# First attention of an eight-image hybrid kernel: values turned with V stationary, denominators summed by GpSimd

## The chip, the cores and the metric

One Trainium2 chip, one core of it. The metric is the time of one execution on the device in microseconds; the median of several executions counts. Engines are named as the profile names them: PE is TensorE's matmul (PEld its weight loads), DVE is VectorE, ACT is ScalarE, POOL is GpSimd, SP is SyncE.

## What is computed

Eight images of 48 x 48 tokens and 128 channels pass through a scan layer, a first attention, a second one in windows, a feed-forward layer, a third attention and a layer of experts. The change lies in the first attention alone:

```python
def _L1_conv_ref(x, Wb, Wc, Wd, gamma):
    b, h, w, c = x.shape                      # 8, 48, 48, 128
    n = h * w                                 # 2304 tokens
    xf = x.reshape(b, n, c)
    q = jnp.einsum('bnc,cd->bnd', xf, Wb)     # 16 channels
    k = jnp.einsum('bnc,cd->bnd', xf, Wc)
    v = jnp.einsum('bnc,cd->bnd', xf, Wd)     # 128 channels
    scores = jnp.einsum('bnd,bmd->bnm', q, k)
    attn = jax.nn.softmax(scores, axis=-1)
    out = jnp.einsum('bnm,bmc->bnc', attn, v).reshape(b, h, w, c)
    return gamma * out + x
```

## The kernel before

A loop over the images runs one stage after another, and each stage ends in a barrier of all engines (`stage`, `all_engine_barrier`). The first attention is `l1_attention`. An image has 18 tiles of 128 tokens (`NT`). The tokens stay in SBUF (`k.X`), and the stage first builds `Q` and `K` (bf16 terms, 96 rows) and `V` (f32, one tile of 128 keys x 128 channels per key tile, with a column of ones behind each). Then come 90 **steps** (`NQ`): five **units** of query tiles (`SEQ`: first the unit with two tiles, then four units with four) times 18 key tiles.

In a step TensorE multiplies one key tile with the unit's queries (L948), which gives scores with keys on the partitions and up to 512 queries in a row; ScalarE takes the exp into one of three slots of `pr` (L996); and one step later TensorE multiplies the exps with the values (L958). There the exps are the stationary operand, 128 queries at a time, and V with its column of ones moves, 129 columns: so a unit's result has queries on the partitions, and the softmax's denominator stands in column 128. VectorE then adds the unit to `k.X` in `add`: a reciprocal, a product with gamma, and one scaled addition per query tile (L1026 to L1029). It does so in the third step of the next unit.

The softmax needs row maxima ahead of the exps. They are found a unit ahead: 24 **pieces** a unit (score matmuls of 384 keys, L928, and a VectorE maximum each, L1038), spread over the first 15 steps of the unit before. After the last piece VectorE forms the maxima of the unit (L1045) and splits them into three bf16 terms (`max_rows`, L843 to L845: three casts and two subtractions in a chain), TensorE **turns** them into rows (L935), ScalarE copies them (L990), and SyncE moves them into the last rows of `Q` (L896), where the score matmul subtracts them.

The order of pieces, turns and steps is written out by the generator `events()`, which every engine walks; each engine works its list in order. TensorE waits before a score for the exp two steps back, before a value matmul for its exp, before a piece for the maximum two pieces back, and before a turn for the split maxima. GpSimd has no work in this stage.

## Time and profile before

| | us |
|---|---|
| timed runs | 9936.14, 9962.65, 9964.27 (median 9962.65) |
| profiled execution | 9933.83, of which 9932.1 are its span |
| PE busy | 7573.5 (76%) |
| PE weight loads busy | 3659.1 (37%) |
| DVE busy | 6666.4 (67%) |
| ACT busy | 4574.4 (46%) |
| POOL busy | 2943.2 (30%) |
| value matmuls L958, 5184 records | 706.2 busy, 277 ns a record |
| score matmuls L948, 720 | 263.1 busy |
| pieces L928, 864 | 262.0 busy |
| maxima of the pieces L1038, 864 | 449.6 busy |
| exps L996, 720 | 399.0 busy |

The busy shares are means over stages with different limits, so a stage is read from windows of time and from its timeline. An f32 matmul leaves two records, each with a weight load; the end of a matmul record is modelled and includes a drain that overlaps the next one, so what a matmul occupies is read from the distance of starts. A timeline row names how long the engine was idle before it and who ended that.

### The profile page before, as it was taken

How to read it: one execution, taken by the hardware profiler on the slowest of the kernel's cores; microseconds unless marked ns; L12 is line 12 of the kernel's file. 1: busy time of each engine (PE TensorE's matmuls, PEld its weight loads, DVE VectorE, ACT ScalarE, POOL GpSimd, SP SyncE). 2: the span in 40 equal slices, each digit the busy share in tenths (PEclk: the TensorE clock that was granted, in tenths of full speed). 3: DMA queues.
4: the chain of work that ended last, by engine and by line, in shares of the span. 5: the costliest groups of instructions: out<-in, count | busy, mean ns of one | idle time of the engine just before them, and what ended most of it. 6: DMA issues, size and time to landing. Idle time of an engine off the chain costs nothing. (4 is left out here: it accounts for less than half of the span.)

```text
span 9932.1 us, 119201 instructions
## 1 busy us (share of the span) xinstructions
PE 7573.5 (76%) x42302; PEld 3659.1 (37%) x42302; DVE 6666.4 (67%) x12455; ACT 4574.4 (46%) x7374; POOL 2943.2 (30%) x2091
## 2 busy tenths in 40 slices
PE   5787778797787967877786977879678777869574
PEld 2352235422353223523354223532235232532353
DVE  5867686585956777576866858667775868668213
ACT  3543544354543635435544545436454355435321
POOL 4700164002801056001730028010560027300332
PEclk9987899888997989978998889879899789988897
DMA  2010000100010000100001000100001000010125
GB/s 90 1 49 1 12 19 1 49 1 20 10 31 19 1 30 1 50 1 15 15 1 49 1 26 1 44 7 1 24 1 49 1 12 10 1 49 1 31 59 185
DMA packets 144629, 240.38 MB, mean 24 GB/s; under 512 B 38379, under 2 KB 109974, under 8 KB 137464
## 3 DMA queue, kind: packets, MB, share of 16 engines
q1 hardware_dynamic: 108944, 199.01, 7.1%
q0 software_dynamic: 16512, 24.07, 0.8%
q10 hardware_dynamic: 18560, 9.44, 0.3%
q8 instruction: 346, 5.67, 0.2%
q14 instruction: 267, 2.19, 0.1%
HBM read 136.31 MB, written 122.79 MB: 26 GB/s over the span
## 5 line engine op out<-in xcount | busy, mean ns | idle before, releaser
L1735 DVE TENSOR_REDUCE l_attention_mx<-bank 128x1 f32<-128x512 f32 (+3 forms) x2880 | 1746.7, 657 | 489.5 <-PE bank L1585 245.8
L1678 ACT ACTIVATE l_attention_pr<-bank 128x1024 f32<-128x1024 f32 (+3 forms) x1856 | 1402.6, 798 | 902.6 <-PE bank L1599 894.9
L720 POOL TENSOR_TENSOR l_scan_hc<-l_scan_state,l_scan_cbc 128x960 f32<-128x960 f32 (+1 forms) x640 | 1357.0, 2136 | 141.0 <-DVE l_scan_state L697 133.5
L628 PE MATMUL bank<-l_scan_hc,cf 128*128 128x480 f32 (+1 forms) x2560 | 1137.4, 564 | 16.5 <-POOL l_scan_hc L720 16.5
L1582 PE MATMUL bank<-l_attention_K,l_attention_Q 48*128 48x512 f16 (+3 forms) x3200 | 1077.9, 400 | 86.4 <-DVE l_attention_mx L1735 64.7
L697 DVE TENSOR_TENSOR_SCAN l_scan_state<-bank,l_scan_end,l_scan_u 128x480 f32<-128x480 f32 (+1 forms) x1024 | 1119.2, 1145 | 7.1 <-ACT bank L665 7.1
L1701 POOL TENSOR_SCALAR_AFFINE_SELECT l_attention_pr<-l_attention_pr 128x256 f32<-128x256 f32 x576 | 232.9, 408 | 2581.5 <-ACT l_attention_pr L1678 2577.0
L1599 PE MATMUL bank<-l_attention_Q,l_attention_K 51*128 51x512 f16 (+3 forms) x3712 | 784.0, 344 | 63.4 <-DMA l_attention_Q<-l_attention_rows 35.8
L1613 PE MATMUL bank<-l_attention_pr,l_attention_V 128*32 128x512 f32 (+3 forms) x7424 | 814.6, 513 | 0.0
L644 ACT ACTIVATE l_scan_cbc<-bank 128x480 f32<-128x480 f32 (+1 forms) x640 | 354.7, 554 | 816.6 <-POOL l_scan_hc L720 624.8
L958 PEld LDWEIGHTS bank<-l_attention_V,l_attention_pr 128*128 128x128 f32 x5184 | 691.9, 194 | 54.8 <-ACT l_attention_pr L996 3.2
L958 PE MATMUL bank<-l_attention_V,l_attention_pr 128*128 128x129 f32 x5184 | 706.2, 277 | 0.0
L1038 DVE TENSOR_REDUCE l_attention_mx<-bank 128x1 f32<-128x384 f32 x864 | 449.6, 554 | 321.0 <-PE bank L928 318.6
L665 ACT ACTIVATE bank<-dt,A 128x960 f32<-128x960 f32 (+1 forms) x640 | 658.1, 1028 | 0.0
L1582 PEld LDWEIGHTS bank<-l_attention_K,l_attention_Q 48*128 48x128 f16 x3200 | 266.0, 96 | 1020.5 <-DVE l_attention_mx L1735 804.5
L628 PEld LDWEIGHTS bank<-l_scan_hc,cf 128*128 128x128 f32 x2560 | 492.5, 195 | 379.0 <-issue 256.7
L996 ACT ACTIVATE l_attention_pr<-bank 128x512 f32<-128x512 f32 (+1 forms) x720 | 399.0, 554 | 484.1 <-PE bank L948 482.7
L680 DVE TENSOR_TENSOR l_scan_u<-xc,bank 128x960 f32<-128x960 f32 (+1 forms) x432 | 470.3, 1089 | 194.8 <-PE bank L610 194.8
L1261 POOL TENSOR_TENSOR X<-X,l_attention_A 128x2304 f32<-128x2304 f32 x8 | 40.3, 5033 | 1837.2 <-DVE l_attention_nmp L845 1837.2
L710 POOL TENSOR_TENSOR l_scan_u<-xc,l_scan_bb 128x960 f32<-128x960 f32 (+1 forms) x208 | 446.1, 2145 | 447.1 <-ACT l_scan_bb L649 447.1
L610 PE MATMUL bank<-D,cb 96*128 96x480 bf16 (+1 forms) x640 | 242.9, 379 | 332.6 <-DVE l_scan_u L680 224.7
L1315 DVE TENSOR_REDUCE l_attention_mx<-bank 128x2 f32<-128x512 f32 (+1 forms) x432 | 353.8, 865 | 180.6 <-PE bank L1169 180.6
(355 smaller groups left out, 12337.9 us busy)
## 6 DMA issues: line engine op xcount, KB each, us to landing
dram_parts<-l_attention_hl SPq DMA_DIRECT2D x64, 576.0 KB, 10.8
l_attention_Q<-dram_parts SPq DMA_DIRECT2D x48, 576.0 KB, 7.3
l_attention_K<-dram_parts SPq DMA_DIRECT2D x48, 576.0 KB, 7.9
dram_y<-dram_zero SPq DMA_DIRECT2D x16, 1152.0 KB, 8.0
l_combine_y<-dram_y SPq DMA_DIRECT2D x8, 2304.0 KB, 17.0
dram_buf<-A SPq DMA_DIRECT2D x10, 1188.0 KB, 13.9
l_expert_xe<-dram_buf SPq DMA_DIRECT2D x48, 247.5 KB, 3.1
X<-in_x SPq DMA_DIRECT2D x16, 576.0 KB, 8.3
```

Of the source, the lines that this page charges most:

```text
L628: ins = nc.tensor.matmul(o, k.cst("ident"), hc[:, q % LAG, h, 0:w], start=False, stop=n == DS - 1)
L665: nc.scalar.activation(decay[:, s % FREE, :, 0:w], m.dt[:, :, t0:t0 + w], ACT.Exp, scale=k.A[:, n:n + 1]).then_inc(z.a_rdy, 1)
L680: nc.vector.tensor_tensor(u[:, s % RU, :, 0:w], m.xc[:, :, t0:t0 + w], mid(bank[:, 4, 0:w], NH2), ALU.mult).then_inc(z.u_rdy, 1)
L697: ins = nc.vector.tensor_tensor_scan(state[:, s % LONG, h, 0:w], decay[:, s % FREE, h, 0:w], u[:, s % RU, h, 0:w], end[:, n, h:h + 1] if c ...
L720: nc.gpsimd.tensor_tensor(hc[:, s % LAG, :, 0:w], state[:, s % LONG, :, 0:w], mid(cbc[:, s % RING, 0:w], NH2), ALU.mult).then_inc(z.hc_rdy, 1)
L958: ins = nc.tensor.matmul(bank[:, 4 + 2 * (i % 2) + j // 2, 256 * (j % 2):256 * (j % 2) + C + 1], pr[:, (q - 1) % 3, j * P:(j + 1) * P], V[ ...
L1038: nc.vector.tensor_reduce(mx[:, j, c:c + 1], bank[:, 2 + q % 2, 0:PW], AX.X, ALU.max).then_inc(z.mx, 1)
L1582: ins = nc.tensor.matmul(bank[:, b, a * n * P:(a + 1) * n * P], Q[at:at + ROWS, r, j * P:(j + 1) * P], K[at:at + ROWS, r, m0 * P:(m0 + n) ...
L1599: ins = nc.tensor.matmul(bank[:, 2 * (e % 2) + a, c0:c0 + w], K[at:at + ROWS + 3, g * NP + hp, mt * P:(mt + 1) * P], Q[at:at + ROWS + 3, g ...
L1613: ins = nc.tensor.matmul(bank[32 * h:32 * h + 32, 7, c0:c0 + w], V[:, mt, g * GL + h, :], pr[:, (GL * s + h) % RING, c0:c0 + w], start=mt ...
L1678: nc.scalar.activation(pr[:, at:at + 2, c0:c0 + w], bank[:, 2 * (e % 2):2 * (e % 2) + 2, c0:c0 + w], ACT.Exp).then_inc(z.p_rdy, 1)
L1735: nc.vector.tensor_reduce(mx[:, units[u][0], h0:h0 + 2 * nh - 1:2, j, m0 // GN], bank[:, first_bank((what, x)), 0:nh * n * P].rearrange("p ...
```

## The change

The roles in the value matmul are exchanged. V is the stationary operand and the exps move, 512 queries at once, so a unit's result has channels on the partitions and queries in the row, in one PSUM bank. V loses its column of ones. The denominators are formed elsewhere: GpSimd adds the exps of all 18 key tiles of a unit in SBUF (`acc`, 17 additions of up to 128 x 512, each waiting for the one before), and one matmul with a matrix of ones (`final`) sums over the partitions and leaves each query's denominator on every partition. ScalarE takes its reciprocal as exp(-ln) (`reciprocals`), VectorE multiplies (`normalise`), TensorE turns the unit back with four transposes (`back`), and VectorE adds gamma times the result to `k.X` in one instruction (`add`). For unit i these steps lie in unit i+1: `final` after the value matmul of key tile 5, `reciprocals` after the exp of step 7, `normalise` in step 8, `back` after the value matmul of key tile 9, `add` in step 11. For the last unit they come at the end of the stage. The ring of exps grows from three slots to nine, and an exp waits until both the value matmul and GpSimd are done with its slot.

```diff
+        RING = 9
...
-        V = t("V1", [P, NT, C + 4])
+        V = t("V1", [P, NT, C])
...
-        pr = t("pr", [P, 3, 512])
-        rd = t("rd", [P, 8])
+        pr, acc = t("pr", [P, RING, 512]), t("acc", [P, 2, 512])
+        rd, ot = t("rd", [P, 512]), t("ot", [P, 2, 512])
+        ones = t("ones1", [P, P])
...
+        SUMS = NT - 1
+        FINAL, BACK = 5, 9
...
+        def summed(q):
+
+            i, mt = divmod(q, NT)
+            return i * SUMS + max(mt, 1)
...
+            def final(i):
+                n = SEQ[i][1] * P
+                pe.wait_ge(z.acc, SUMS * (i + 1))
+                nc.tensor.matmul(bank[:, 6 + i % 2, 0:n], ones[:], acc[:, i % 2, 0:n], start=True, stop=True).then_inc(z.den_ps, 1)
+
+            def back(i):
+                pe.wait_ge(z.ot_rdy, i + 1)
+                for j in range(SEQ[i][1]):
+                    ins = nc.tensor.transpose(bank[:, 4 + i % 2, j * P:(j + 1) * P], ot[:, i % 2, j * P:(j + 1) * P], k.cst("ident"))
+                ins.then_inc(z.back_ps, 1)
...
-                        j0, n = SEQ[i]
+                        n = SEQ[i][1] * P
                         pe.wait_ge(z.p_rdy, q)
                         if mt == 0 and i >= 2:
                             pe.wait_ge(z.out_rdy, i - 1)
-                        for j in range(n):
-
-                            ins = nc.tensor.matmul(bank[:, 4 + 2 * (i % 2) + j // 2, 256 * (j % 2):256 * (j % 2) + C + 1],
-                                                   pr[:, (q - 1) % 3, j * P:(j + 1) * P], V[:, mt, 0:C + 1],
-                                                   start=mt == 0 and j % 2 == 0, stop=mt == NT - 1, skip_group_check=True)
+                        p = pr[:, (q - 1) % RING, 0:n]
+                        ins = nc.tensor.matmul(bank[:, 4 + i % 2, 0:n], V[:, mt, :], p, start=mt == 0, stop=mt == NT - 1)
                         ins.then_inc(z.pv, 1)
+                        if i and mt == FINAL:
+                            final(i - 1)
+                        if i and mt == BACK:
+                            back(i - 1)
+            final(NG - 1)
+            back(NG - 1)
...
+            def reciprocals(i):
+                n = SEQ[i][1] * P
+                act.wait_ge(z.den_ps, i + 1)
+                if i:
+                    act.wait_ge(z.ot_rdy, i)
+                nc.scalar.activation(rd[:, 0:n], bank[:, 6 + i % 2, 0:n], ACT.Ln).then_inc(z.ln_rdy, 1)
+                act.wait_ge(z.ln_rdy, i + 1)
+                nc.scalar.activation(rd[:, 0:n], rd[:, 0:n], ACT.Exp, scale=-1.0).then_inc(z.rden, 1)
...
-                    if q >= 3:
-                        act.wait_ge(z.pv, q - 2)
-                    nc.scalar.activation(pr[:, q % 3, 0:n], bank[:, q % 2, 0:n], ACT.Exp).then_inc(z.p_rdy, 1)
+                    if q >= RING:
+                        act.wait_ge(z.pv, q - RING + 1)
+                        act.wait_ge(z.acc, summed(q - RING))
+                    nc.scalar.activation(pr[:, q % RING, 0:n], bank[:, q % 2, 0:n], ACT.Exp).then_inc(z.p_rdy, 1)
+                    if q > NT and q % NT == FINAL + 2:
+                        reciprocals(q // NT - 1)
+            reciprocals(NG - 1)
...
+        @block.gpsimd
+        def _(pool):
+            for i, (j0, n) in enumerate(SEQ):
+                a = acc[:, i % 2, 0:n * P]
+                if i >= 2:
+                    pool.wait_ge(z.den_ps, i - 1)
+                for mt in range(1, NT):
+                    q = i * NT + mt
+                    pool.wait_ge(z.p_rdy, q + 1)
+                    if mt > 1:
+                        pool.wait_ge(z.acc, summed(q) - 1)
+                    nc.gpsimd.tensor_tensor(a, pr[:, (q - 1) % RING, 0:n * P] if mt == 1 else a, pr[:, q % RING, 0:n * P],
+                                            ALU.add).then_inc(z.acc, 1)
...
+            def normalise(i):
+                n = SEQ[i][1] * P
+                dve.wait_ge(z.rden, i + 1)
+                dve.wait_ge(z.pv, NT * (i + 1))
+                if i >= 2:
+                    dve.wait_ge(z.back_ps, i - 1)
+                nc.vector.tensor_tensor(ot[:, i % 2, 0:n], bank[:, 4 + i % 2, 0:n], rd[:, 0:n], ALU.mult).then_inc(z.ot_rdy, 1)
...
             def add(i):
                 j0, n = SEQ[i]
-                dve.wait_ge(z.pv, NT * (i + 1))
-                acc = bank[:, 4 + 2 * (i % 2):6 + 2 * (i % 2), :].rearrange("p b (j c) -> p (b j) c", c=256)
-                link(nc.vector.reciprocal(rd[:, 0:n], acc[:, 0:n, C]))
-                link(nc.vector.tensor_scalar(rd[:, 4:4 + n], rd[:, 0:n], k.c_gamma, None, ALU.mult))
-                for j in range(n):
-                    ins = nc.vector.scalar_tensor_tensor(k.X[:, j0 + j, :], acc[:, j, 0:C], rd[:, 4 + j:5 + j],
-                                                         k.X[:, j0 + j, :], ALU.mult, ALU.add)
-                ins.then_inc(z.out_rdy, 1)
+                dve.wait_ge(z.back_ps, i + 1)
+                x = k.X[:, j0:j0 + n, :].rearrange("p j c -> p (j c)")
+                nc.vector.scalar_tensor_tensor(x, bank[:, 4 + i % 2, 0:n * P], k.c_gamma, x, ALU.mult, ALU.add).then_inc(z.out_rdy, 1)
...
-                elif what == "step" and q and q % NT == 2:
-                    if q > NT:
+                elif what == "step" and q > NT:
+                    if q % NT == FINAL + 3:
+                        normalise(q // NT - 1)
+                    elif q % NT == BACK + 2:
                         add(q // NT - 1)
+            normalise(NG - 1)
             add(NG - 1)
```

In the rows of order below, the line, the operation, result<-inputs and the shape of the result stand in a row, and x4 means four in succession. TensorE at the end of the stage, before:

```order
L948 MATMUL bank<-l_attention_Q,l_attention_K 128x512
L958 MATMUL bank<-l_attention_V,l_attention_pr 128x129 x8
L116 UNCONDITIONAL_BRANCH
L1137 UNCONDITIONAL_BRANCH
L346 MATMUL bank<-cf,l_attention_V 128x128 x18
```

and with the change:

```order
L969 MATMUL bank<-l_attention_Q,l_attention_K 128x512
L978 MATMUL bank<-l_attention_pr,l_attention_V 128x512 x2
L933 MATMUL bank<-l_attention_acc,l_attention_ones 128x512
L938 MATMUL bank<-cf,l_attention_ot 128x128 x4
L116 UNCONDITIONAL_BRANCH
L1195 UNCONDITIONAL_BRANCH
L346 MATMUL bank<-cf,l_attention_V 128x128 x18
```

The four value matmuls of a step (L958) have become one (L978), and behind the last two stand the matmul with ones (L933) and the four transposes (L938); L346 belongs to the stage behind, whose barrier lies at L116.

VectorE from the last pieces of the stage (maxima for the last unit) to the add of the last unit but one, before:

```order
L1038 TENSOR_REDUCE l_attention_mx<-bank 128x1 x20
L1045 TENSOR_REDUCE l_attention_nm<-l_attention_mx 128x4
L843 CAST l_attention_nmp<-l_attention_nm 128x4
L844 TENSOR_TENSOR l_attention_nm<-l_attention_nm,l_attention_nmp 128x4
L843 CAST l_attention_nmp<-l_attention_nm 128x4
L844 TENSOR_TENSOR l_attention_nm<-l_attention_nm,l_attention_nmp 128x4
L845 CAST l_attention_nmp<-l_attention_nm 128x4
L1026 RECIPROCAL l_attention_rd<-bank 128x4
L1027 TENSOR_SCALAR l_attention_rd<-l_attention_rd,col 128x4
L1029 SCALAR_TENSOR_TENSOR X<-bank,l_attention_rd,X 128x128 x4
```

and with the change:

```order
L1093 TENSOR_REDUCE l_attention_mx<-bank 128x1 x5
L1086 SCALAR_TENSOR_TENSOR X<-bank,col,X 128x512
L1093 TENSOR_REDUCE l_attention_mx<-bank 128x1 x5
L1100 TENSOR_REDUCE l_attention_nm<-l_attention_mx 128x4
L843 CAST l_attention_nmp<-l_attention_nm 128x4
L844 TENSOR_TENSOR l_attention_nm<-l_attention_nm,l_attention_nmp 128x4
L843 CAST l_attention_nmp<-l_attention_nm 128x4
L844 TENSOR_TENSOR l_attention_nm<-l_attention_nm,l_attention_nmp 128x4
L845 CAST l_attention_nmp<-l_attention_nm 128x4
L1080 TENSOR_TENSOR l_attention_ot<-bank,l_attention_rd 128x512
L1086 SCALAR_TENSOR_TENSOR X<-bank,col,X 128x512
```

The chain L1100 to L845 (L1045 to L845 before) is the same; the three operations of the add behind it became the multiplication (L1080) and one addition (L1086), and the same two stand for the unit before among the pieces.

GpSimd, from the stage ahead to the stage behind, before:

```order
L810 TENSOR_TENSOR dt<-l_finish_ya,zs 128x2x480 x4
L810 TENSOR_TENSOR dt<-l_finish_ya,zs 128x2x384
L116 UNCONDITIONAL_BRANCH
L1257 UNCONDITIONAL_BRANCH
L1261 TENSOR_TENSOR X<-X,l_attention_A 128x2304
L1263 TENSOR_TENSOR X<-X,b_o 128x2304
```

and with the change:

```order
L810 TENSOR_TENSOR dt<-l_finish_ya,zs 128x2x384
L116 UNCONDITIONAL_BRANCH
L1036 UNCONDITIONAL_BRANCH
L1047 TENSOR_TENSOR l_attention_acc<-l_attention_pr 128x256
L1047 TENSOR_TENSOR l_attention_acc<-l_attention_acc,l_attention_pr 128x256 x16
L1047 TENSOR_TENSOR l_attention_acc<-l_attention_pr 128x512
L1047 TENSOR_TENSOR l_attention_acc<-l_attention_acc,l_attention_pr 128x512 x16
```

Between the products of the scan layer (L810) and the additions of the second attention (L1261 before), where nothing stood, there are now 17 additions a unit, 16 of which read what the one before wrote.

## Rows read from the trace of the kernel before

**Rows 1.** Windows: us, busy PE, PEld, DVE, ACT, POOL (instructions), PEclk, DMA share, GB/s

```profile
540.00:560.00 20.00, 19.80 (x153) 17.49 (x152) 11.54 (x26) 8.45 (x16) 0.00 (x0) 1.00 0.01 2
...
620.00:624.00 4.00, 0.00 (x0) 0.00 (x0) 3.30 (x30) 0.47 (x2) 0.00 (x0) 0.50 0.00 0
```

**Rows 2.** Timeline, steps without pieces: start us, us, engine line op out<-in xcount [idle]

```profile
592.99 0.38 PE L948 MATMUL bank<-l_attention_Q,l_attention_K 99*128 99x512 bf16 x1
...
593.21 1.06 PE L958 MATMUL bank<-l_attention_V,l_attention_pr 128*128 128x129 f32 x8
593.41 0.60 ACT L996 ACTIVATE l_attention_pr<-bank 128x512 f32<-128x512 f32 x1 [0.52 <-PE bank L948]
...
594.11 0.38 PE L948 MATMUL bank<-l_attention_Q,l_attention_K 99*128 99x512 bf16 x1
```

**Rows 3.** Timeline, steps with two pieces, and the maxima chain's first row in that unit

```profile
560.96 0.38 PE L948 MATMUL bank<-l_attention_Q,l_attention_K 99*128 99x512 bf16 x1
...
562.07 0.49 PE L928 MATMUL bank<-l_attention_K,l_attention_Q 96*128 96x384 bf16 x2
...
562.40 0.38 PE L948 MATMUL bank<-l_attention_Q,l_attention_K 99*128 99x512 bf16 x1
...
563.49 0.18 DVE L1045 TENSOR_REDUCE l_attention_nm<-l_attention_mx 128x4 f32<-128x24 f32 x1
```

**Rows 4.** Timeline, the turn of the last unit's maxima

```profile
588.69 0.60 ACT L996 ACTIVATE l_attention_pr<-bank 128x512 f32<-128x512 f32 x1 [0.84 <-PE bank L948]
589.37 0.18 DVE L1045 TENSOR_REDUCE l_attention_nm<-l_attention_mx 128x4 f32<-128x24 f32 x1
...
589.79 0.16 DVE L844 TENSOR_TENSOR l_attention_nm<-l_attention_nm,l_attention_nmp 128x4 f32<-128x4 f32 x1
...
590.61 0.22 PE L935 MATMUL bank<-cb,l_attention_nmp 128*12 128x128 bf16 x1 [1.06 <-DVE l_attention_nmp L845]
...
590.76 0.39 PE L948 MATMUL bank<-l_attention_Q,l_attention_K 99*128 99x512 bf16 x1
```

**Rows 5.** Timeline of PE at the stage's start: four transposes, two 512-column f32 matmuls

```profile
466.13 1.07 PE L346 MATMUL bank<-cf,X 128*128 128x128 f32 x8 [1.11 <-PEq L125]
...
469.66 1.02 PE L909 MATMUL bank<-l_attention_xT,w_b 128*96 128x512 f32 x2
470.52 1.02 PE L909 MATMUL bank<-l_attention_xT,w_c 128*96 128x512 f32 x2
```

**Rows 6.** Groups by form on POOL: xcount | busy us, mean ns | idle before

```profile
L720 POOL TENSOR_TENSOR l_scan_hc<-l_scan_state,l_scan_cbc 128x960 f32<-128x960 f32 x512 | 1127.3, 2218 | 107.9 <-DVE l_scan_state L697 101.8 <-ACT l_scan_cbc L644 3.6
...
L1263 POOL TENSOR_TENSOR X<-X,b_o 128x2304 f32<-128x2304 f32 x8 | 40.6, 5070 | 0.6
...
L1261 POOL TENSOR_TENSOR X<-X,l_attention_A 128x2304 f32<-128x2304 f32 x8 | 40.3, 5033 | 1837.2 <-DVE l_attention_nmp L845 1837.2
```

**Rows 7.** Timeline in the feed-forward layer: VectorE with two SBUF inputs beside POOL

```profile
791.07 5.24 POOL L1358 TENSOR_TENSOR X<-X,l_ffn_Z 128x2304 f32<-128x2304 f32 x1 [89.41 <-DVE l_ffn_Z L333]
791.45 5.32 DVE L1375 TENSOR_TENSOR l_ffn_val<-l_ffn_hot,cf 128x432 f32<-128x432 f32 x1
```

**Rows 8.** Timeline of the scan layer's end: VectorE with a PSUM input beside POOL

```profile
450.56 2.21 POOL L810 TENSOR_TENSOR dt<-l_finish_ya,zs 128x960 f32<-128x960 f32 x1 [2.62 <-ACT l_finish_ya L784]
450.59 0.95 DVE L819 TENSOR_TENSOR l_finish_yc<-dt,bank 128x768 f32<-128x768 f32 x1 [0.27 <-ACT l_finish_ya L784]
```

**Rows 9.** Timeline of the stage's end: last score, and the last unit's add

```profile
613.01 0.38 PE L948 MATMUL bank<-l_attention_Q,l_attention_K 99*128 99x512 bf16 x1
...
615.27 0.18 DVE L1026 RECIPROCAL l_attention_rd<-bank 128x4 f32<-128x4 f32 x1 [18.25 <-PE bank L958]
...
615.76 1.12 DVE L1029 SCALAR_TENSOR_TENSOR X<-bank,l_attention_rd,X 128x128 f32<-128x128 f32 x4
```

**Rows 10.** Groups by form on DVE: 512 columns with an input from PSUM

```profile
L1012 DVE SCALAR_TENSOR_TENSOR l_attention_r<-l_attention_hi,cf,bank 96x512 f32<-96x512 bf16 x64 | 47.3, 739 | 24.4 <-ACT l_attention_hi L973 23.5
L835 DVE TENSOR_TENSOR X<-X,bank 128x512 f32<-128x512 f32 x32 | 21.9, 685 | 32.7 <-PE bank L764 32.7
```

4 lines of the change are left out of this document (2 added, 2 removed).

## The prediction

> **What bounds the kernel now.** I read three views: busy time by window, the timeline of the first attention, and groups of instructions by form. The windows first: in 20 us of this stage TensorE is busy 19.80 us at granted clock 1.00 (2.4 GHz), VectorE 11.54, ScalarE 8.45, GpSimd not at all [rows 1]. So TensorE bounds the stage. The timeline shows what a step costs it. A step is one key tile against a unit of four query tiles: one score matmul, then four value matmuls for the tile before. Scores start 1.12 us apart [rows 2]; over the last unit it is 17 steps from 594.11 to 613.01 [rows 2, 9], 1.112 us each: 0.22 for the score, 0.89 for the values. Two pieces of the row maxima make it 1.44 [rows 3], so 0.163 each. The exp starts 0.42 us after its score and takes 0.60 [rows 2], ready before TensorE asks for it. A unit with pieces takes 25.88 us from one maxima chain to the next [rows 3, 4]: 18 x 1.112 + 24 x 0.163 = 23.9 is work, about 1.4 is the wait for the maxima to be turned (chain from 589.37, TensorE idle 1.06 before the turn, next score at 590.76) [rows 4], and some 0.6 is left, in which VectorE's add of the unit before holds up the pieces. The last unit runs from 594.11 to 616.88: 22.77 us. There are 8 images with five units each: unit 0 has two query tiles, units 1 to 4 have four, unit 4 has no pieces.
>
> **Value matmuls.** 4 x 129 moving columns become 1 x 512. The near row is a 512-column f32 matmul in this same stage: starts at 469.66 and 470.52, so 0.86 us at clock 1.00 [rows 5]. It replaces 0.89. A step falls from 1.112 to 0.22 + 0.86 = 1.08 us: 0.58 us per full unit, 0.3 for unit 0. The weight loads drop from eight records to two, but they overlapped the matmuls anyway.
>
> **Denominator and turning back.** Each unit adds one 512-column matmul with ones (0.86) and four transposes. Four transposes of the same form span 1.07 us [rows 5]; less a drain of 0.16 (1.02 - 0.86 in the same rows) they occupy 0.9. In the stream that is 1.76 us in units 2, 3 and 4, and half, 0.88, in unit 1.
>
> **VectorE.** The lump of reciprocal, scale and four adds (615.27 to 616.88, 1.61 us [rows 9]) becomes a multiply of 0.69 and an add of 0.74 [rows 10], two steps apart. Of the 0.6 us that the lump cost TensorE I take all back in units 2 and 3 and 0.2 in unit 1; the bound is nothing back. The multiply waits for ScalarE, and the reduces of the next pieces are queued behind it; two pieces of slack on TensorE cover that. ScalarE runs Ln and Exp of the denominators (0.60 each) behind the eighth exp of a unit; it is idle 0.52 us in a step without pieces [rows 2] and more with them, so the next exp is about 0.7 us late against a slack of 0.3 to 0.6 on TensorE. I take nothing; without that cover it is 0.5 us in three units, 12 us in all.
>
> **GpSimd.** It is new here. The rows have adds of 960 and 2304 columns, 2218 and 5033 ns [rows 6]: 2.09 ns a column and 0.27 fixed, so 1.28 us for 512 columns. Scaled down from 2304 alone it is 1.12; this is the lower end. An add that waits for the one before starts 0.08 us later (two in a row: idle 0.6 us over 8 [rows 6]). I take 1.36 a step, since 960 is the nearest width. The Trainium skill, GPSIMD Engine Reference, section "Elementwise — side-by-side cycle accounting", gives about 2.6 cycles of 1.2 GHz per element for such an add; as an estimate 512 columns are 1.11 us, the sum would be that of the lower end below, and the 2.18 ns per column of the 2304 row agree with it.
> In units with pieces 17 x 1.36 = 23.1 us lie under TensorE's 26 to 27, hidden; the matmul with ones comes five steps into the next unit, when the adds are done. In the last unit nothing hides them. The first add needs the exp of key tile 1: 1.08 + 1.02 + 0.05 = 2.15 us into the unit. 17 adds later it is 25.3, while TensorE's last value matmul is done at 18 x 1.08 + 1.76 + 0.86 + 0.2 = 22.3. Then one after another: ones 1.07, Ln and Exp 1.3, multiply 0.74, transposes 1.12, add 0.79, sum 5.0. The unit ends at 30.3 instead of 22.77: **7.5 us** more. The stage ends in a barrier, so all of it shows.
>
> **The lock.** A VectorE operation with two SBUF inputs stood still behind a GpSimd add: 432 columns took 5.32 us and ended 0.46 us after the add [rows 7]. One with an input in PSUM ran beside an add at 0.95 us for 768 columns [rows 8]. So reduces, multiply and final add are free of it, but the chain of maxima holds two subtractions with both inputs in SBUF (one at 589.79), and TensorE waits for that chain [rows 4]. At that time GpSimd is about to add key tile 14, whose exp ends at 589.3: it holds VectorE until about 590.65, **0.85 us**; then it has no exp left, and the second subtraction is free. Three turns of 0.85 and one of 0.3 (narrow adds) make 2.9 us an image. Bounds: nothing, or one add in arrears at each turn, 0.85 + 1.28. The Trainium skill, SBUF — State Buffer, section "Who interferes with whom", has the same rule and adds that copies and casts in a two-port mode are caught as well. By that the casts of the chain would wait too, 0.2 us earlier at each turn, some 5 us in all; no row here shows a cast doing so.
>
> **Sum per image.** Unit 0: -0.3. Unit 1: 0.88 - 0.58 - 0.2 = +0.1. Units 2 and 3: 1.76 - 0.58 - 0.6 = +0.58 each. Unit 4: +7.5. Lock: +2.9. Together **+11.4 us**, times 8 images **+91 us**. The profiled execution took 9933.83 us (span 9932.1), the sum gives 10025. Of the three timed runs one (9936.14) lies at that level and two (9962.65, 9964.27) some 29 us higher; a median can fall at either, so I go halfway, +15: **10040 us**.
>
> **Rivals.**
> *Weight loads bind, and the kernel gets faster.* In the window PEld is busy 17.49 of 20 us [rows 1]. If loads and not columns set the 0.89 us, two loads in place of eight would free TensorE. It decides at the price where 13.7 us an image of other terms (11.4 + 2.3) is paid back over 81 full-width steps: 0.17 us a step, a value matmul of 0.72. Were it 0.43, half of the 0.86, 81 x 0.46 = 37 us would go: 9934 - 8 x 23.6 = 9745. Against it: the 512-column row took 0.86 with its own fresh loads at the full clock [rows 5]. The Trainium skill, Perfetto Trace Analysis, section "Identifying the Most-Contended Engine", judges TensorE's headroom by the busy share of weight loads; by that rule this rival would win, and the 0.86 speaks against it.
> *GpSimd sets the pace of every unit.* From 27.3 / 17 = 1.6 us an add it is later than TensorE throughout, and the nine slots of exps run full. At 1.75 us: 2.5 us in each of three units, 6.6 in the last, 8 x 14 = 113 us more than forecast, 10150. For it: spans on GpSimd are rough, and each add waits for the one before. Against: 2304 columns in pairs show 0.08 between them [rows 6].
> *No difference.* Adds at 1.12 + 0.08 = 1.2 us end at 22.6 in the last unit, hardly behind TensorE, so it costs 4.8 in place of 7.5; without the lock an image is -0.3 + 0.1 + 1.16 + 4.8 = +5.8 us, 46 us in all. On the lower level that is 9980, within 0.3% of the 9962.65 median. For it: the 2304 row. Against: small adds carry a fixed part.
>
> **How the numbers follow.** Forecast 0.78, GpSimd's pace 0.10, no difference 0.10, loads bind 0.02. The range: low end 9985, near 9934 + 46; high end 9963 + 146 = 10110, with 7.2 us of lock (three turns of 2.13 and one of 0.8), 0.1 us more per add (1.7) and the tail's transposes at half the clock (0.9), as granted after the idle end of this stage now (0.50 [rows 1]): 18.3 us an image. Two measurements of this kernel differ by up to 0.3% without cause, 30 us; hence faster 0.02, same 0.10, slower 0.88.
>
> **What would show it.** Right: value matmuls 0.43 us apart by record (two to a matmul), scores 1.08 apart where no piece lies; GpSimd adds of 512 columns near 1.28 us, 544 of them; a subtraction of the maxima chain that lasts up to 1 us; units of 27 us; some 8 us from the last value matmul to the last add, with about 3 of them waiting for GpSimd. Wrong: a value matmul under 0.8, adds over 1.6, or TensorE waiting for exps whose slots are taken. The prediction fails as a whole if the last unit does not grow by at least 4 us.

## The result, and the profile after

The changed kernel takes 10099.07 us (median of four runs, 10087.26 to 10103.24), the kernel before 9963.46 (9936.14 to 9966.43). The ratio is 1.0135, 95% interval 1.0123 to 1.0147: slower, by 135.6 us. The forecast was 10040 in a range of 9985 to 10110. The profiled execution took 10098.35 us, its span is 10096.6.

The windows after the change, with the columns of [rows 1]: first a stretch with pieces, then the two parts of the first attention's tail, then the whole first attention, the second and the third of the first image.

```profile
540.00:560.00 20.00, 20.00 (x70) 9.75 (x70) 9.87 (x19) 9.70 (x18) 16.03 (x13) 1.00 0.00 1
619.60:623.50 3.90, 0.04 (x2) 0.01 (x1) 0.00 (x0) 0.00 (x0) 3.56 (x3) 1.00 0.00 0
623.50:628.60 5.10, 2.23 (x6) 1.00 (x6) 1.44 (x2) 1.23 (x2) 0.00 (x0) 0.60 0.00 0
...
464.00:628.80 164.80, 138.83 (x485) 65.91 (x485) 85.08 (x170) 72.69 (x136) 98.45 (x85) 0.94 0.00 1
628.80:792.00 163.20, 128.26 (x1036) 68.72 (x1036) 96.95 (x214) 69.74 (x103) 10.10 (x2) 0.84 0.29 75
819.20:1200.90 381.70, 339.22 (x2192) 109.93 (x2192) 275.86 (x551) 211.38 (x300) 36.34 (x75) 0.85 0.01 1
```

The same three stages of the kernel before:

```profile
465.70:617.10 151.40, 133.50 (x925) 107.70 (x925) 82.45 (x188) 67.77 (x126) 0.00 (x0) 0.95 0.00 1
617.10:779.50 162.40, 125.93 (x1036) 68.08 (x1036) 96.91 (x214) 69.52 (x103) 10.10 (x2) 0.85 0.29 75
806.70:1187.20 380.50, 336.92 (x2192) 111.44 (x2192) 275.24 (x551) 211.63 (x300) 36.37 (x75) 0.86 0.00 1
```

In the stream TensorE is as full as before (20.00 of 20 us), and its weight loads have halved (9.75 against 17.49 [rows 1]) without a gain. The first attention grew by 13.4 us in this image, and 3.9 us of its tail pass with only GpSimd at work. The second attention, which the change does not touch, grew as well.

The turn of the last unit's maxima (timeline; answers to [rows 4]) and the steps behind it ([rows 2]):

```profile
588.00 5.50 POOL L1047 TENSOR_TENSOR l_attention_acc<-l_attention_acc,l_attention_pr 128x512 f32<-128x512 f32 x4
...
592.22 0.16 DVE L844 TENSOR_TENSOR l_attention_nm<-l_attention_nm,l_attention_nmp 128x4 f32<-128x4 f32 x1
592.41 1.12 DVE L843 CAST l_attention_nmp<-l_attention_nm 128x4 bf16<-128x4 f32 x1
593.57 0.16 DVE L844 TENSOR_TENSOR l_attention_nm<-l_attention_nm,l_attention_nmp 128x4 f32<-128x4 f32 x1
...
593.99 0.22 PE L956 MATMUL bank<-cb,l_attention_nmp 128*12 128x128 bf16 x1 [2.04 <-DVE l_attention_nmp L845]
...
597.38 0.38 PE L969 MATMUL bank<-l_attention_Q,l_attention_K 99*128 99x512 bf16 x1
597.60 1.02 PE L978 MATMUL bank<-l_attention_pr,l_attention_V 128*128 128x512 f32 x2
598.46 0.38 PE L969 MATMUL bank<-l_attention_Q,l_attention_K 99*128 99x512 bf16 x1
```

A step is 1.08 us (597.38 to 598.46), as forecast. The chain stands still once, behind an add of GpSimd: the cast at 592.41 ends at 593.53, when the four adds end (593.50). TensorE waits 2.04 us ahead of the turn, not 1.06. What is held here is a cast, not a subtraction.

The tail (timeline; answers to [rows 9]):

```profile
601.03 15.38 POOL L1047 TENSOR_TENSOR l_attention_acc<-l_attention_acc,l_attention_pr 128x512 f32<-128x512 f32 x11
616.55 6.89 POOL L1047 TENSOR_TENSOR l_attention_acc<-l_attention_acc,l_attention_pr 128x512 f32<-128x512 f32 x5
...
617.66 1.97 PE L978 MATMUL bank<-l_attention_pr,l_attention_V 128*128 128x512 f32 x4
...
623.50 1.13 PE L933 MATMUL bank<-l_attention_acc,l_attention_ones 128*128 128x512 f32 x2 [3.86 <-POOL l_attention_acc L1047]
624.66 0.60 ACT L1014 ACTIVATE l_attention_rd<-bank 128x512 f32<-128x512 f32 x1 [6.20 <-PE bank L933]
625.29 0.63 ACT L1016 ACTIVATE l_attention_rd<-l_attention_rd 128x512 f32<-128x512 f32 x1
625.95 0.69 DVE L1080 TENSOR_TENSOR l_attention_ot<-bank,l_attention_rd 128x512 f32<-128x512 f32 x1 [14.02 <-ACT l_attention_rd L1016]
626.70 1.11 PE L938 MATMUL bank<-cf,l_attention_ot 128*128 128x128 f32 x4 [2.08 <-DVE l_attention_ot L1080]
627.85 0.75 DVE L1086 SCALAR_TENSOR_TENSOR X<-bank,col,X 128x512 f32<-128x512 f32 x1 [1.21 <-PE bank L938]
```

Sixteen adds take 22.41 us (601.03 to 623.44), 1.40 each. Then one operation follows another, 5.10 us from 623.50 to 628.60, with the four transposes at half clock (0.60 granted in the mean of this stretch). Groups by form (columns as in [rows 6]; answers to [rows 6, 10], and the casts of the chain, the last line as they were before the change):

```profile
L1047 POOL TENSOR_TENSOR l_attention_acc<-l_attention_acc,l_attention_pr 128x512 f32<-128x512 f32 x512 | 648.6, 1267 | 133.0 <-ACT l_attention_pr L1031 67.8 <-POOL l_attention_acc L1047 3.5
...
L1080 DVE TENSOR_TENSOR l_attention_ot<-bank,l_attention_rd 128x512 f32<-128x512 f32 x32 | 22.0, 686 | 229.9 <-ACT l_attention_rd L1016 229.9
...
L843 DVE CAST l_attention_nmp<-l_attention_nm 128x4 bf16<-128x4 f32 x64 | 33.1, 517 | 2.2
...
L843 DVE CAST l_attention_nmp<-l_attention_nm 128x4 bf16<-128x4 f32 x64 | 10.9, 170 | 2.2
```

An add is 1.267 us (forecast 1.28); with 1.40 from one to the next, the gap is 0.13, not 0.08. A cast takes 0.517 us in the mean, where it took 0.170.

Two tables for what follows. Units in us, from the first score of a unit to that of the next (the last to the stage's closing barrier), in the first image; in brackets the longest of the eight images, where they differ (unit 0 differs by up to 0.3 in every kernel). The stage is the mean of eight images, between closing barriers:

| kernel | unit 0 | 1 | 2 | 3 | 4 | stage |
|---|---|---|---|---|---|---|
| before | 19.2 | 24.91 | 25.88 | 25.71 | 23.01 | 151.4 |
| after | 19.65 | 27.10 (27.79) | 27.13 | 26.84 (28.42) | 31.45 (32.38) | 165.8 |
| maxima in PSUM | 19.3 | 24.99 | 26.05 | 25.89 | 32.36 | 161.2 |
| last unit on VectorE | 19.66 | 27.23 (27.80) | 27.12 | 26.84 | 26.86 | 160.6 |
| narrow adds | 19.2 | 25.00 | 26.05 | 25.89 | 26.86 (27.11) | 155.7 |
| turn filled | 19.5 | 26.10 | 27.13 | 26.85 | 32.36 | 164.6 |
| tail filled | 19.6 | 27.27 (27.79) | 27.12 | 26.84 (27.00) | 30.96 | 164.7 |
| three edits at once | 19.1 | 23.91 | 24.97 | 24.81 | 26.86 (27.32) | 152.5 |
| before, late turn | 19.3 | 23.81 | 24.77 | 24.60 | 23.01 | 148.0 |
| before, late turn, add cut | 19.2 | 23.78 | 24.21 | 24.05 | 23.01 | 146.9 |

Medians, and the mean of eight images of two untouched stages in the profiled execution. The first two lines are single executions, the two profiled ones of the kernel before; each ratio is to the median of the kernel before in the same round of runs (9963.46 to 9967.17):

| kernel | us | ratio to before (95%) | second attention | third |
|---|---|---|---|---|
| before, first profile | 9933.83 | | 162.4 | 376.7 |
| before, second profile | 9960.83 | | 162.4 | 379.5 |
| after | 10099.07 | 1.0135 (1.0123 to 1.0147) | 164.3 | 380.8 |
| maxima in PSUM | 10072.94 | 1.0108 (1.0093 to 1.0124) | 164.3 | 381.4 |
| last unit on VectorE | 10064.62 | 1.0104 (1.0088 to 1.0119) | 164.0 | 381.4 |
| narrow adds | 9996.26 | 1.0031 (1.0019 to 1.0043) | 162.0 | 381.3 |
| turn filled | 10100.39 | 1.0140 (1.0124 to 1.0155) | 163.6 | 382.0 |
| tail filled | 10105.53 | 1.0147 (1.0131 to 1.0162) | 163.7 | 382.6 |
| three edits at once | 9979.32 | 1.0013 (1.0004 to 1.0022) | 161.9 | 380.9 |
| before, idle delay | 10087.56 | 1.0117 (1.0101 to 1.0132) | 164.8 | 381.2 |
| before, busy delay | 10100.88 | 1.0129 (1.0113 to 1.0144) | 164.5 | 381.3 |
| before, late turn | 9937.52 | 0.9968 (0.9956 to 0.9980) | 162.6 | 379.6 |
| before, late turn, add cut | 9940.53 | 0.9975 (0.9963 to 0.9987) | 164.6 | 380.4 |
| the same, 0.9 us later | 9931.35 | 0.9968 (0.9956 to 0.9980) | 162.9 | 377.4 |

### The profile page after: what moved, and what is told of

Same layout as the page of the kernel before. It is cut to its first block and busy times, and to the rows that moved or that the text cites. A ratio compares the mean times of both kernels' runs of the same rounds, so it can differ in the third digit from the quotient of the medians.

```text
span 10096.6 us, 113468 instructions
## 1 busy us (share of the span) xinstructions
PE 7694.9 (76%) x38782; PEld 3345.6 (33%) x38782; DVE 6692.2 (66%) x12311; ACT 4617.0 (46%) x7454; POOL 3730.2 (37%) x2771
## 5 line engine op out<-in xcount | busy, mean ns | idle before, releaser
L1640 PE MATMUL bank<-l_attention_K,l_attention_Q 48*128 48x512 f16 (+3 forms) x3200 | 1103.8, 410 | 76.9 <-DVE l_attention_mx L1793 58.2
L1671 PE MATMUL bank<-l_attention_pr,l_attention_V 128*32 128x512 f32 (+3 forms) x7424 | 841.4, 528 | 0.0
L1047 POOL TENSOR_TENSOR l_attention_acc<-l_attention_acc,l_attention_pr 128x512 f32<-128x512 f32 (+1 forms) x640 | 741.3, 1158 | 184.7 <-ACT l_attention_pr L1031 108.8
L978 PE MATMUL bank<-l_attention_pr,l_attention_V 128*128 128x512 f32 (+1 forms) x1440 | 697.9, 567 | 1.3 <-ACT l_attention_pr L1031 1.3
L1834 POOL DMA_INDIRECT dram_buf<-A,to x324 | 347.8, 1074 | 108.4 <-issue 93.3
```

The source lines that it names most:

```text
L978: ins = nc.tensor.matmul(bank[:, 4 + i % 2, 0:n], V[:, mt, :], p, start=mt == 0, stop=mt == NT - 1)
L1047: nc.gpsimd.tensor_tensor(a, pr[:, (q - 1) % RING, 0:n * P] if mt == 1 else a, pr[:, q % RING, 0:n * P], ALU.add).then_inc(z.acc, 1)
L1640: ins = nc.tensor.matmul(bank[:, b, a * n * P:(a + 1) * n * P], Q[at:at + ROWS, r, j * P:(j + 1) * P], K[at:at + ROWS, r, m0 * P:(m0 + n) ...
L1671: ins = nc.tensor.matmul(bank[32 * h:32 * h + 32, 7, c0:c0 + w], V[:, mt, g * GL + h, :], pr[:, (GL * s + h) % RING, c0:c0 + w], start=mt ...
```

## Experiments

**Narrow adds.** All of GpSimd's adds cut to 64 columns.

```diff
-                a = acc[:, i % 2, 0:n * P]
+                a = acc[:, i % 2, 0:64]
...
-                    nc.gpsimd.tensor_tensor(a, pr[:, (q - 1) % RING, 0:n * P] if mt == 1 else a, pr[:, q % RING, 0:n * P],
+                    nc.gpsimd.tensor_tensor(a, pr[:, (q - 1) % RING, 0:64] if mt == 1 else a, pr[:, q % RING, 0:64],
...
+            nc.vector.memset(acc[:], 1.0).then_inc(z.ones, 1)
```

> The changed kernel with every add of GpSimd cut to 64 columns of the 512 or 256; the denominators are therefore not the sums, all else is issued as before. An add should fall from 1.27 us to about 0.4 (0.27 fixed and 64 columns at 2.09 ns). My theory: GpSimd costs the changed kernel two things, the 3.9 us for which TensorE waits for the last add in the last unit, and about 0.7 to 1.0 us at each of three turns of the maxima, where VectorE stands behind an add. Both go: some 6 to 7 us an image, 10099 becomes about 10048 (10035 to 10060), the first attention falls from 165.8 to about 159 us. Rival: the longer units come from the arrangement (matmul with ones, transposes, multiply and add of the unit before), not from GpSimd. Then only the 3.9 us go: 10068. In both, the later stages stay slower than in the kernel before if their cost hangs on TensorE's idle time at the end of the first attention, of which some 5 us are left.

Measured 9996.26, below both forecasts. The first attention lost 10.1 us, not 6 or 7. An add took 0.318 us:

```profile
L1048 POOL TENSOR_TENSOR l_attention_acc<-l_attention_acc,l_attention_pr 128x64 f32<-128x64 f32 x640 | 203.5, 318 | 640.5 <-ACT l_attention_pr L1031 640.5
```

Units 1 to 3 are within 0.18 us of the kernel before. So the arrangement (matmul with ones, transposes, multiply, add) costs next to nothing there: GpSimd's work is the cause of the loss in the stream, and the rival is out. Of the last unit, 3.85 us over the 23.01 of before stay; that is the new serial tail without GpSimd.

**Maxima in PSUM.**

```diff
-                    link(nc.vector.tensor_reduce(nm[:, j0:j0 + n], mx[:, j0:j0 + n, :], AX.X, ALU.max, negate=True))
-                    max_rows(nc, link, nm[:, j0:j0 + n], nmp[:, q % 2, 0:3 * n].rearrange("p (a j) -> p a j", a=3), z.parts)
+                    m = bank[:, 3, 400 + 8 * (q % 2):400 + 8 * (q % 2) + n]
+                    link(nc.vector.tensor_reduce(m, mx[:, j0:j0 + n, :], AX.X, ALU.max, negate=True))
+                    max_rows(nc, link, m, nmp[:, q % 2, 0:3 * n].rearrange("p (a j) -> p a j", a=3), z.parts)
```

> The changed kernel with the row maxima of the chain kept in PSUM in place of SBUF, so that each cast and each subtraction of the chain has one input at most in SBUF. My theory: the 0.5 to 1.2 us that a cast or subtraction now takes is VectorE held by a running add of GpSimd, because both work from SBUF; the wait of TensorE ahead of the turn falls from 2.03 us to about 1.1, three turns an image at 0.9 and one at 0.4: 3.1 us an image, 25 us in all, 10099 becomes 10074. Rival: the chain is late for another reason (the multiply and add of the unit before push VectorE's queue back), and the time stays at 10099, with the chain's operations near 0.17 us but the turn as late as now.

Measured 10072.94. Groups by form on VectorE, and TensorE's turn of the last unit's maxima and its matmul with ones:

```profile
L844 DVE TENSOR_TENSOR bank<-bank,l_attention_nmp 128x4 f32<-128x4 f32 x64 | 10.9, 170 | 2.2
L843 DVE CAST l_attention_nmp<-bank 128x4 bf16<-128x4 f32 x64 | 10.3, 161 | 2.2
...
588.52 0.22 PE L956 MATMUL bank<-cb,l_attention_nmp 128*12 128x128 bf16 x1 [1.09 <-DVE l_attention_nmp L845]
...
618.00 2.07 PE L933 MATMUL bank<-l_attention_acc,l_attention_ones 128*128 128x512 f32 x2 [3.83 <-POOL l_attention_acc L1047]
```

The casts fall from 517 ns to 161 with the same adds beside them, the wait ahead of the last turn from 2.04 us to 1.09, and units 1 to 3 to the values of narrow adds. That is the lock, and nothing else of GpSimd, since its adds kept their width. It gave back 5.2 us an image in the stream (after minus this kernel over units 0 to 3, mean of eight images), and the last unit took 0.6 of it again: its matmul with ones lasted 2.07 us, at half clock, in place of 1.13. The first attention so fell by 4.6 us an image, 37 in all, and the time by 26: the forecast of 10074 came true with another split than 3.1 us an image.

**Last unit on VectorE.**

```diff
-            for i, (j0, n) in enumerate(SEQ):
+            for i, (j0, n) in enumerate(SEQ[:-1]):
...
+                    if NQ - NT < q < NQ:
...
+                        nc.vector.tensor_tensor(a, pr[:, (q - 1) % RING, :] if q == NQ - NT + 1 else a, pr[:, q % RING, :],
+                                                ALU.add).then_inc(z.acc, 1)
```

> The changed kernel with the 17 adds of the last unit on VectorE, which has little to do there, in place of GpSimd. My theory: the last add of GpSimd ends 3.86 us after TensorE could use it; on VectorE an add of 512 columns should take 0.5 to 0.7 us, less than a step, so the wait of 3.86 us falls to under 0.8. 3.2 us an image, 26 us in all: 10099 becomes about 10073. Rival: the tail is bound by its own serial chain of matmul, Ln, Exp, multiply, transposes and add whatever ends the sums, because ScalarE's last exp or TensorE's value matmul come as late; then less than 1 us an image goes, 10092 or more.

The first edit is on GpSimd, the second on VectorE, at each step of the last unit. Measured 10064.62. Timeline of the tail:

```profile
619.59 1.97 PE L978 MATMUL bank<-l_attention_pr,l_attention_V 128*128 128x512 f32 x4
...
621.39 1.02 PE L933 MATMUL bank<-l_attention_acc,l_attention_ones 128*128 128x512 f32 x2
...
624.49 0.66 PE L938 MATMUL bank<-cf,l_attention_ot 128*128 128x128 f32 x4 [2.08 <-DVE l_attention_ot L1080]
...
620.48 0.69 DVE L1109 TENSOR_TENSOR l_attention_acc<-l_attention_acc,l_attention_pr 128x512 f32<-128x512 f32 x1 [0.39 <-ACT l_attention_pr L1031]
```

The wait of 3.86 us is gone, and the matmul with ones and the transposes run at full clock (1.02 and 0.66 against 1.13 and 1.11). The last unit is 26.86, as with narrow adds: GpSimd's lag costs 4.6 us an image or more, over the serial tail's 3.85.

**Tail filled.** Dead matmuls in TensorE's idle time.

```diff
-            final(NG - 1)
+            for r in range(6):
+                ins = nc.tensor.matmul(bank[:, 0, :], V[:, 0, :], pr[:, 0, :], start=True, stop=True)
+                if r == 3:
+                    final(NG - 1)
...
```

> The changed kernel with six dead matmuls of 512 columns on TensorE while it waits in the tail of the first attention: four before the matmul with ones (3.4 us of the 3.86 that it is idle there) and two behind it. Nothing waits for them that would not wait anyway. The stages behind the first attention, which the change does not touch, are slower in the changed kernel (second attention 164.3 against 162.4 us, third 380.8 against 376.7, mean of eight images) and spend more time at half the granted clock. My theory: the idle time of TensorE at the end of the first attention is what lowers the clock in what follows; filled, the second attention goes back to about 162.4 and the last transposes run at 2.4 GHz (0.5 us less), 2.4 us an image, 20 us; the third attention, over 150 us behind, may follow or not: 10080 without it, 10045 with it. Rival: the clock of the later stages hangs on when they begin, not on what TensorE does in the tail; then at most the transposes gain, and the time stays at 10095 to 10105.

Measured 10105.53. The transposes did run at full clock (last unit 30.96), but the second attention stayed at 163.7 and the third at 382.6. So the theory that the idle tail slows the later stages fell. The first attention is 1.1 us an image shorter, and the time is not.

**Idle delay and busy delay**, both in the kernel before.

```diff
...
+            pool.wait_ge(z.out_rdy, NG)                # idle delay
+            for r in range(6):
+                pool.wait_ge(z.dead, r + 1)
+                nc.gpsimd.tensor_tensor(dead[:], dead[:], dead[:], ALU.add).then_inc(z.dead, 1)
...
+            for r in range(18):                        # busy delay
+                ins = nc.tensor.matmul(bank[:, 0, :], V[:, 0, 0:C], pr[:, 0, :], start=True, stop=True)
...
```

> The kernel before with six dead adds of 960 columns on GpSimd behind the last add of the first attention, one after the other: some 6 x 2.3 = 13.8 us in which TensorE is idle, in each of 8 images, 110 us. It asks what a mere delay does to stages that are not touched. Theory A: the second and third attention take one of several times, by the clock that happens to be granted, whatever is ahead of them; the profiled run of the kernel before was a lucky one, and the time rises by 110 us plus or minus some 30: 1.008 to 1.014. Theory B: idle time of TensorE ahead of them slows them by 6 us an image, as the changed kernel seemed to show: 110 + 50, 1.016. In the trace: the third attention near 380 us as the mean of eight images by A and above 382 by B.

> The kernel before with 18 dead matmuls of 512 columns (0.86 us each, 15.5 us) behind the last value matmul of the first attention. They start some 3 us before that stage's end now, so the delay is about 12 us in each of 8 images, 96 us, with TensorE busy in it. Theory A (the later stages' clock is not set by what is ahead): 96 us plus or minus 30, 1.007 to 1.013, with a third attention like that of the idle delay. Theory B (idle time of TensorE slows what follows): second attention at 162.4 and third at 376 us, below those of the idle delay by 6 us an image.

The six dead adds took 11.11 us together, less than reckoned, and the stage grew by 11.2; the 18 matmuls made it 14.1 longer. Times 8 that is 90 and 113 us; measured were 122 and 135 (against a median of 9965.81 in those runs). The second attention holds 19 and 17 us of the rest, and the third is at 381.2 and 381.3: a busy delay spares them no more than an idle one, so theory B is out. Theory A comes nearer for the third attention (near 380; B said above 382 behind the idle delay); that the second would be slower too it had not said. The busy delay shows that the second, too, takes one of several lengths behind one and the same stage. Windows of its first and its fourth image, first and second attention:

```profile
465.40:630.90 165.50, 148.97 (x961) 114.39 (x961) 82.48 (x188) 67.78 (x126) 0.00 (x0) 0.96 0.00 1
630.90:796.80 165.90, 128.03 (x1036) 68.49 (x1036) 97.02 (x214) 69.59 (x103) 10.10 (x2) 0.84 0.29 74
...
4005.00:4170.50 165.50, 148.97 (x961) 114.38 (x961) 82.46 (x188) 67.77 (x126) 0.00 (x0) 0.96 0.00 1
4170.50:4332.40 161.90, 125.83 (x1036) 67.90 (x1036) 96.94 (x214) 69.52 (x103) 10.10 (x2) 0.85 0.30 75
```

The same stage ahead, the same instructions, and 4 us of difference, with less time at half clock in the shorter one (by the clock records 47.8 against 54.6 us).

**The kernel before, profiled again.** No edit.

> The kernel before, once more under the profile. Its profiled execution took 9933.83 us, while the median of its runs is 9963 to 9966. Theory: that execution was one in which the third attention found TensorE at full clock in more images than usual (374.2 us in four of eight; 374.2 comes hardly ever in the profiles of the other kernels). At the usual level near 9965 the mean of the third attention should be about 380 us, all other stages as they were: the first attention 151.4, the second 162.4. Rival: the 30 us lie spread over all stages, or in the gaps between them.

9960.83, with the first two attentions unchanged and the third at 379.5: 2.8 us an image, 22 of the 27 us between the two profiles. The first profile has both kinds side by side, first and second image:

```profile
1963.70:2337.80 374.10, 329.83 (x2192) 108.31 (x2192) 275.20 (x551) 211.48 (x300) 36.37 (x75) 0.88 0.01 1
```

374.10 us at clock 0.88 stands against 380.50 at 0.86 in the fence on the kernel before, above. The execution on which the prediction was built had four images of the short kind; the second profile has none below 374.7 and one there.

**Turn filled.** One dead matmul ahead of each turn.

```diff
+                    if q:
+                        nc.tensor.matmul(bank[:, 6 + (q - 1) % 2, :], V[:, 0, :], xT[:, 0:512], start=True, stop=True)
                     pe.wait_ge(z.parts, q + 1)
```

> The changed kernel with one dead matmul of 512 columns (0.86 us at full clock) on TensorE ahead of each of the four later turns of the maxima, while it waits there for VectorE's chain. In the changed kernel unit 1 takes 27.1 to 27.8 us, 2.1 to 2.8 above 24.99 with the maxima in PSUM, though its own turn explains about 1.1 of that; at its start, behind the turn of unit 0 with 1.67 us of idle time, the granted clock is 0.60 for 4.3 us. Theory: the longer idle time ahead of that turn costs TensorE its clock, and this is the other 1.1 us. With 0.86 us of it filled, the clock stays at 1.00 there, and unit 1 falls to about 26.0 us, while units 2 and 3 stay at 27.1 and 26.8 (their lock is not touched): 1.1 to 1.8 us an image, 9 to 14 us. Rival: the clock falls there in any case, since what it does hangs on other things than this wait; unit 1 stays at 27 and the time at 10099.

The turn in unit 0, in the changed kernel and with the maxima in PSUM:

```profile
513.66 0.22 PE L956 MATMUL bank<-cb,l_attention_nmp 128*12 128x128 bf16 x1 [1.67 <-DVE l_attention_nmp L845]
```

```profile
512.49 0.22 PE L956 MATMUL bank<-cb,l_attention_nmp 128*12 128x128 bf16 x1 [1.32 <-DVE l_attention_nmp L845]
```

Behind that turn the window of the changed kernel, then that of this one, where 0.81 us of the wait is left:

```profile
515.20:519.50 4.30, 4.30 (x13) 2.29 (x12) 1.58 (x3) 1.58 (x3) 1.57 (x3) 0.60 0.00 1
```

```profile
515.00:519.30 4.30, 3.57 (x18) 2.15 (x19) 1.22 (x5) 1.97 (x5) 2.18 (x3) 1.00 0.00 1
```

The clock stays at 1.00, and unit 1 falls to 26.10: the rest of what unit 1 had lost, 1.0 us in the first image and 1.7 at most, was half clock behind the longer wait. By the clock records unit 1 has 2.4 to 3.4 us at half clock in each of the eight images of the changed kernel, and none here or with the maxima in PSUM. The time did not move (10100.39, where 9 to 14 us less were expected). The first attention is 1.2 us an image shorter (164.6 against 165.8), though its last unit now always has the longer of its two lengths; in the profile the third attention is longer by as much (382.0 against 380.8). Why the median kept nothing of the gain is not shown.

**Late turn** in the kernel before: the maxima end a step earlier, the turn stays.

```diff
-        SPREAD = 15
+        SPREAD = 14
-                if turn is not None:
+                if turn is not None and q >= due:
-                        turn = i + 1
+                        turn, due = i + 1, q + (2 if q >= 0 else 1)
```

> The kernel before with the 24 pieces of a unit spread over 14 steps in place of 15, and the turn of the maxima left at the same step, so that VectorE has a whole step for its chain before TensorE needs it. In the kernel before TensorE stands still for 1.06 us ahead of each turn and starts the next score 1.39 us after the chain began. Theory: with the chain one step earlier that wait goes, about 1.0 to 1.2 us at four turns an image, 4 to 5 us, 32 to 40 us in all: 0.9960 to 0.9968 of the kernel before. Rival: the pieces, closer together, wait for VectorE by as much as the turn saves; then nothing changes, 0.999 to 1.001.

0.9968 (0.9956 to 0.9980), 9937.52 us, at the edge of what was expected. Units 1 to 3 lose 1.1 us each, unit 0 nothing. Around the turn TensorE no longer waits:

```profile
585.16 1.06 PE L958 MATMUL bank<-l_attention_V,l_attention_pr 128*128 128x129 f32 x8
...
586.16 0.22 PE L935 MATMUL bank<-cb,l_attention_nmp 128*12 128x128 bf16 x1
586.32 0.39 PE L948 MATMUL bank<-l_attention_Q,l_attention_K 99*128 99x512 bf16 x1
```

**Three edits at once** in the changed kernel: maxima in PSUM, last unit on VectorE, late turn (diffs as above).

> The changed kernel with three edits at once: maxima in PSUM, the last unit's adds on VectorE, and the turn one step behind the maxima. The first two alone gave first attentions of 161.2 and 160.6 us against 165.8; the two gains lie in different units, and together they should give 155.7, as the kernel with narrow adds did. The late turn should take about 1.0 us at each of four turns, 151.5, which is the first attention of the kernel before: ratio 1.000 to 1.003 to the kernel before. If the gains did not add, because the adds of GpSimd then fall behind in earlier units and run into the slots of the exps, it would stay above 1.005.

1.0013, as expected, and with an interval (1.0004 to 1.0022) above 1; the gains add (152.5 us, where 151.5 was expected). What stays over the kernel before with the late turn is 4.5 us an image, 3.85 of it the tail.

**Late turn with the add cut in four**, and the same with one dead add of 384 columns at the stage's end:

```diff
-                    if q > NT:
-                        add(q // NT - 1)
+                elif what == "step" and q > NT and 0 <= q % NT - 2 < SEQ[q // NT - 1][1] and q < NQ:
+                    add(q // NT - 1, [q % NT - 2])
...
+            nc.gpsimd.tensor_tensor(dead[:], dead[:], dead[:], ALU.add)
```

> The kernel before with the late turn (unit times 23.80, 24.77 and 24.60 us in place of 24.91, 25.88 and 25.71) and, besides, VectorE's add of the unit before cut into its four tiles, one behind each of four steps, in place of one lump of 1.61 us. Theory: of the 0.84 and 0.67 us by which units 2 and 3 are still above 23.93 us of work, most is the lump, during which no row maximum is taken and TensorE runs out of pieces; cut up it fits between the pieces: about 1.5 us an image, 12 us in all, ratio 0.9955 to 0.9965. Rival: the single operations wait for each other and for PSUM as before and cost the same; ratio as with the late turn alone, 0.9968, and units 2 and 3 at 24.8 and 24.6.

> The kernel with the late turn and the add cut in four (first attention 146.9 us, second 164.6, with an extra stretch of half clock at 122.9 to 126.3 us into the second), with one dead add of 384 columns on GpSimd behind its last operation, some 1.1 us, so that the first attention is again as long as with the late turn alone (148.0). Theory: how much of the second attention runs at half clock depends on the moment at which it begins, against something that is not in the kernel's hands; moved by 1.1 us the extra stretch goes, the second attention returns to 162.4 to 162.8 us, and the kernel is no slower than without the delay, 9932 to 9940. Rival: cutting up the add, or TensorE's idle time, set the clock; the second attention stays at 164.6, and the time rises by 8 x 1.1 = 9 us to about 9950.

The cut took 1.1 us an image off the first attention and gained nothing: 9940.53 against 9937.52. The second attention went from 162.6 to 164.6. With the stage 0.9 us longer again, it returned to 162.9, and the time was 9931.35, lower though more work is done. One stretch of the second attention, 122.9 to 126.3 us after its start, without and with the delay:

```profile
735.10:738.50 3.40, 3.40 (x24) 1.37 (x22) 0.00 (x0) 1.59 (x3) 0.00 (x0) 0.50 0.00 0
```

```profile
738.20:741.60 3.40, 3.40 (x44) 1.69 (x42) 0.42 (x1) 2.74 (x4) 0.00 (x0) 1.00 0.00 0
```

Nearly the same place in the program runs at 1.2 GHz in the one and at 2.4 GHz in the other. That speaks for the moment at which the stage begins. It is not proof for the whole time: two of eight images still took 164.0, and this profile also has three short third attentions. The intervals of the three late-turn kernels overlap; the late turn alone is the simplest that beats both kernels.

## Why the prediction was right, and where it missed

The sign and the main mechanism held: a serial tail behind GpSimd's lag in the last unit, and a lock on the maxima chain. The size was 59 us short.

- **Value matmuls**: right, 1.08 a step in the full units. Unit 0 gained nothing (19.32 us in the mean with the maxima in PSUM, 19.28 before), where 0.3 was forecast; why is not shown. The rival in which weight loads bind is out: they halved and a value matmul still took 0.86 (597.60 to the next score at 598.46).
- **Last unit**: forecast +7.5, measured +8.45 in the first image (597.38 to 628.60 against 22.77) and +8.7 in the mean. The term mis-sized is the gap between adds, 0.13 in place of 0.08: the last add ended 26.06 us into the unit, not 25.3. The serial part was 5.1 (5.0), in part by luck: its transposes, priced at 1.12 from a row misread (see the next point), took 1.11 because they ran at half clock, and 0.66 at full clock (last unit on VectorE). The Trainium skill, GPSIMD Engine Reference, section "Elementwise — side-by-side cycle accounting", gives about 2.6 cycles an element, from which 1.11 us an add had been estimated; the 1.267 measured disagree, and the rival of no difference, which stood on such an add, falls with it.
- **Transposes turning back**: the step that failed by misreading. The row at 466.13 [rows 5] counts eight transposes, and I took it for four. Four take 0.43 of TensorE in the stream, not 0.9: at 610.54 they start and the next score at 610.97. Units 2 and 3 without the lock cost +0.17 each, not +0.58.

```profile
610.54 0.60 PE L938 MATMUL bank<-cf,l_attention_ot 128*128 128x128 f32 x4
610.97 0.38 PE L969 MATMUL bank<-l_attention_Q,l_attention_K 99*128 99x512 bf16 x1
```

- **ScalarE's Ln and Exp**: taken as nothing; TensorE waited 0.17 us for the next exp in the last unit.
- **Lock**: forecast 2.9 us an image through subtractions; it cost 5.2. Of the 32 chains over four columns each was held once, 27 in a cast and 5 in a subtraction. The direct wait is 3.5 us (0.4 in unit 0; 1.1 in unit 1, from turn filled; 1.08 and 0.96 in units 2 and 3), near the forecast. The Trainium skill, SBUF — State Buffer, section "Who interferes with whom", says that casts in a two-port mode are caught as well; the trace agrees (1.12 us at 592.41), where I had kept to subtractions. By that rule the prediction had named some 5 us more over the eight images, 0.6 an image, with which its 2.9 would have been 3.5. The remaining 1.7 of the 5.2 are half clock behind the wait, mostly in unit 1 (and 3.4 us at half clock in unit 3 of two images), a term that the sum lacked.
- **The sum**: +14.4 us in the first attention against +11.4, 115 us against 91, 24 of the 59. By units without the lock it is 0.0, +0.1, +0.2, +0.2 and +8.7, and 5.2 of lock, against -0.3, +0.1, +0.6, +0.6, +7.5 and 2.9: what the transposes were overpriced by hides part of what the last unit and the lock were underpriced by. The level was set 15 us above the first profile; the median lies 30 above it, another 15. The second attention, which the sum held unchanged, is 1.9 us slower in the profile, 15 more. The last 5 lie in other stages and between runs.

So a quarter of the error came from the base, a profile of the faster kind: in eleven of the twelve profiles of other kernels, and in the second one of the kernel before, the third attention is at 379.5 us or above, not at 376.7.

## What to carry to other kernels

Moving a sum off a busy engine does not pay by itself: here the new matmul and transposes took back what the value matmuls saved, and units 1 to 3 stood 0.1 to 0.2 us above the kernel before even with GpSimd's cost removed. Where nothing hides the slower engine's end it costs more: in the last unit the lag and each new serial operation stand in full, so give that unit's sums to an engine that is idle there. Beside GpSimd adds like these, keep even tiny VectorE chains that somebody waits for out of two-input and cast forms on SBUF; a PSUM home for four columns gave back 26 us here. Before a profile is used as a base, compare its time with the other runs, and look for stages that differ between repeats inside it.

## What was not expected of the hardware

- A cast of 128x4 elements, 0.17 us alone, lasted up to 1.28 us beside a GpSimd add. Read from PSUM it took 0.161 us with none held.
- A wait of 1.67 us in place of 1.32 ahead of a turn was followed by 4.3 us at granted clock 0.60; the half clock cost 1.0 to 1.7 us, the longer wait 0.35.
- The same stage with the same stages ahead of it took 161.9 or 165.9 us (second attention), and 374.1 or 380.5 us (third), by how much of it ran at 1.2 GHz. A gain of 1.1 us ahead of the second attention was lost in it (162.6 to 164.6), and a delay of 0.9 us brought that stage back to 162.9. What sets the moment of the fall was not settled.
